# Six products of a vector with a matrix on TensorE, column by column, instead of as sums along rows on VectorE

### Which function is being tuned?

```python
def reference(x, Wq, bq, Wk, bk, Wv, bv, Wo, bo, W, b, lora_down, lora_up, down_aux, up_aux, c, wmod):
    # x (8, 2048, 512), c (8, 512), wmod (512, 6 * 512)
    mod = (silu(c) @ wmod).reshape(8, 6, 1, -1)
    sa, ca, ga, sb, cb, gb = (mod[:, i] for i in range(6))
    ga = (2 * (ga >= 0) - 1) * maximum(abs(ga), 0.25)          # gb alike
    h = layernorm(x) * (1 + ca) + sa
    x = x + ga * window_attention(h, Wq, bq, Wk, bk, Wv, bv, Wo, bo)   # one head in windows of 128, step 64
    h = layernorm(x) * (1 + cb) + sb
    return x + gb * (h @ (W + up_aux @ lora_up @ lora_down @ down_aux).T + b)
```

### Which lines change?

VectorE's sums go, and with them the row of silu(c) that ScalarE and TensorE made for them. The weight is loaded untransposed. TensorE multiplies each 128x128 block of it, as the stationary operand, with one column of `silu_c` (`mod_sums`): 4 x 4 matmuls of one moving column in plain fp32 for each of the six products, and VectorE copies the four result columns out of PSUM (`take_mod`). CA and SA are made before the first transposes, GA ahead of the last value weights, GB in step -2, CB ahead of the first scores, SB behind the bias row product. The loads of the next part of the weight wait for TensorE's sums instead of VectorE's. The gate rows and their copies on ScalarE and VectorE move behind the sums that they need.

```diff
-    wmod_t = wmodT.rearrange("(k c p) i -> k p c i", c=CH, p=P)
+    wmod_t = wmod.rearrange("(c p) (k m) -> k p c m", p=P, m=D)
...
                     if j == 1:
-                        sp.wait_ge(mod_made, summed[CA])
+                        sp.wait_ge(mod_summed, nth[CA])
                         load_mod(GA, stage[:, 0])
...
-                sp.wait_ge(mod_made, summed[GA])
+                sp.wait_ge(mod_summed, nth[GA])
                 load_mod(GB, stage[:, 0])
...
-                sp.wait_ge(mod_made, summed[GB])
+                sp.wait_ge(mod_summed, nth[GB])
                 load_mod(CB, stage[:, 0])
...
-                sp.wait_ge(mod_made, summed[CB])
+                sp.wait_ge(mod_summed, nth[CB])
                 load_mod(SB, stage[:, 0])
...
-                sp.wait_ge(mod_made, summed[SB])
+                sp.wait_ge(mod_summed, nth[SB])
                 sp.dma_start(r2_row[:], b.partition_broadcast(P)).then_inc(in_b, 16)
...
+                def mod_sums(kind, weight, o):
+
+                    pe.wait_ge(silu_step, 3)
+                    pe.wait_ge(in_mod[kind], 16)
+                    for k in range(CH):
+                        for c in range(CH):
+                            last = pe.matmul(o[:, k:k + 1], weight[:, c, chunk(k)], silu_c[:, c:c + 1], start=c == 0,
+                                             stop=c == CH - 1)
+                    last.then_inc(mod_summed, 1)
+
                 def value_weights(j):
...
                     for n in range(CH):
+                        if j == 0 and vo_banks[n] is bank_o:
+                            pe.wait_ge(mod_taken, nth[SA])
                         last = three(vo_banks[n][:], lambda w: vo_w[:, w, j, chunk(n)], lambda w: ff_w[:, w, j, :],
                                      j == 0, j == CH - 1)
                         if j == CH - 1:
...
-                    if j == 0:
-
-                        pe.wait_ge(silu_rep_made, 1)
-                        for k in range(CH):
-                            last = pe.transpose(bank_t1[:, chunk(k)], silu_rep[:, k, :], ident[:])
-                        last.then_inc(silu_row_made, 1)
...
                     last.then_inc(made, 1)
-                pe.wait_ge(silu_taken, 1)
+                mod_sums(CA, stage[:, 0], bank_o[:, CH:2 * CH])
+                mod_sums(SA, stage[:, 1], bank_o[:, 0:CH])
                 transpose_n1(0)
                 transpose_n1(1)
 
@@ -404,8 +408,9 @@
                 transpose_n1(3)
 
                 pe.wait_ge(kap_taken, 2)
+                mod_sums(GA, stage[:, 0], bank_u[:, 0:CH])
+                value_weights(3)
                 row_from(ga_rep, bank_u, rep_made, ROW_GA, row_made)
-                value_weights(3)
 
...
                         row_from(z_rep, bank_t2, z_rep_made, 1, z_row_made)
+                        pe.wait_ge(vog_made, 1)
+                        mod_sums(GB, stage[:, 0], scores[:, 0:CH])
...
                         pe.wait_ge(vog_lo, CH)
                         values(0)
+                        pe.wait_ge(mod_taken, nth[GB])
+                        mod_sums(CB, stage[:, 0], scores[:, 0:CH])
                     t = s
                     if has(t):
                         pe.wait_ge(u_lo, t // GROUP * GROUP + GROUP)
                         if t == 0:
-                            pe.wait_ge(vog_made, CH)
+                            pe.wait_ge(mod_taken, nth[CB])
                         at, q = t % RING * P, t % GROUP * P
                         for k in range(CH):
                             last = three(scores, lambda w: uT[:, w, t // GROUP % 2, k, q:q + P],
...
                         row_product(bv_rep, lambda w, j: ff_w[:, w, j, :], bank_y[:], bvo_made)
+                        pe.wait_ge(row_taken, ROW_GB)
+                        mod_sums(SB, stage[:, 0], bank_o[:, 0:CH])
+                        pe.wait_ge(mod_taken, nth[SB])
                         ff_weights(0)
                         ff_weights(1)
                     for t in values_at(s):
...
-                        act.wait_ge(one_added, 1)
-                        act.wait_ge(mod_made, summed[SA])
+                        act.wait_ge(mod_taken, nth[SA])
...
-                act.wait_ge(silu_step, 3)
-                repeat(silu_rep, silu_c[:]).then_inc(silu_rep_made, 1)
...
-                act.wait_ge(silu_row_made, 1)
-                high(silu_row[:], bank_t1[:], silu_taken)
...
-                act.wait_ge(gate_step, 8)
-                act.wait_ge(wo_lo, 3)
-                repeat(gb_rep, gate_c[:]).then_inc(rep_made, 1)
...
                     if s == -2:
                         act.wait_ge(z_row_made, 1)
                         high(z_row[:], bank_t2[:], z_row_taken)
+                        act.wait_ge(gate_step, 8)
+                        act.wait_ge(wo_lo, 3)
+                        repeat(gb_rep, gate_c[:]).then_inc(rep_made, 1)
...
-                        act.wait_ge(mod_made, summed[SB])
+                        act.wait_ge(mod_summed, nth[SB])
                         high(bvo_row, bank_y[:], bvo_taken)
...
-                def modulation(kind, src):
-
-                    dve.wait_ge(in_mod[kind], 16)
-                    for k in range(CH):
-                        dve.tensor_tensor_reduce(src[:, k, :], src[:, k, :], silu_row[:], 1.0, 0.0, ALU.mult, ALU.add,
-                                                 modc[:, kind, k:k + 1]).then_inc(mod_made, 1)
-
-                def add_one(kind):
-                    dve.wait_ge(mod_made, summed[kind])
-                    dve.tensor_scalar(modc[:, kind, :], modc[:, kind, :], 1.0, None, ALU.add).then_inc(one_added, 1)
+                def take_mod(kind, src):
+                    dve.wait_ge(mod_summed, nth[kind])
+                    if kind in (CA, CB):
+                        dve.tensor_scalar(modc[:, kind, :], src, 1.0, None, ALU.add).then_inc(mod_taken, 1)
+                    else:
+                        dve.tensor_copy(modc[:, kind, :], src).then_inc(mod_taken, 1)
 
                 def gates(kind, before):
 
                     g = modc[:, kind, :]
-                    dve.wait_ge(mod_made, summed[kind])
...
-                dve.wait_ge(silu_taken, 1)
-                modulation(CA, stage[:, 0])
-                add_one(CA)
                 first_variances()
                 low_m(0)
...
                 low_m(2)
                 low_m(3)
+                dve.wait_ge(mod_summed, nth[SA])
+                take_mod(CA, bank_o[:, CH:2 * CH])
+                take_mod(SA, bank_o[:, 0:CH])
                 low_vo(0)
-                modulation(SA, stage[:, 1])
                 low_vo(1)
                 normalise1(2)
...
-                dve.wait_ge(one_added, 1)
+                dve.wait_ge(mod_taken, nth[SA])
                 dve.tensor_tensor(z_ca[:], z_cols, modc[:, CA, :], ALU.mult).then_inc(z_step, 1)
-                dve.wait_ge(mod_made, summed[SA])
...
                 dve.reduce_sum(kap_parts[:, 1:2], z_ca[:], AX_X).then_inc(z_step, 1)
-                modulation(GA, stage[:, 0])
                 low_vo(2)
-                gates(GA, 0)
-                dve.wait_ge(gate_step, 4)
-                dve.wait_ge(wo_lo, 1)
-                dve.tensor_copy(ga_rep, gate_c[:].unsqueeze(2).broadcast_to([P, CH, P])).then_inc(rep_made, 1)
                 normalise1(3)
                 low_vo(3)
...
                 variance1(GROUP + 1)
-                modulation(GB, stage[:, 0])
-                gates(GB, 4)
+                take_mod(GA, bank_u[:, 0:CH])
+                gates(GA, 0)
+                dve.wait_ge(gate_step, 4)
+                dve.wait_ge(wo_lo, 1)
+                dve.tensor_copy(ga_rep, gate_c[:].unsqueeze(2).broadcast_to([P, CH, P])).then_inc(rep_made, 1)
                 dve.wait_ge(lora_hi, 1)
...
                     if s == -2:
-                        modulation(CB, stage[:, 0])
-                        add_one(CB)
+                        take_mod(GB, scores[:, 0:CH])
+                        gates(GB, 4)
                     if s == 0:
                         dve.wait_ge(lora_hi, 2)
                         mid_band = slice(BAND, 2 * BAND)
                         low(lora_out[mid_band], up_raw[mid_band], lora_out[mid_band], lora_split)
+                        take_mod(CB, scores[:, 0:CH])
...
                     if s == 0:
                         low_values(0)
-                        modulation(SB, stage[:, 0])
+                        take_mod(SB, bank_o[:, 0:CH])
...
-        "wmodT": host(np.asarray(L0_wmod).T),
+        "wmod": host(L0_wmod),
```

More of the change, by code:

```diff
@@ L28, with adaln_block_program @@
 FIRST = 4 - T1
-def adaln_block_program(nc, x, wq_wk, wv_wo, wmodT, wT, bias_cols, bo, b, down_cols, down_aux, up_cols,
+def adaln_block_program(nc, x, wq_wk, wv_wo, wmod, wT, bias_cols, bo, b, down_cols, down_aux, up_cols,
                         up_auxT, c_cols, out):
@@ L36, in adaln_block_program @@
     N = S // P
-    KINDS = wmodT.shape[0] // D
+    KINDS = wmod.shape[1] // D
```

(24 more changed lines are left out.)

### What does the profiler show before the change?

One profiled execution on the slowest core, in us unless ns is written; L12 is line 12 of the kernel. 1 busy time (PEld: TensorE's weight loads), 2 busy tenths in 40 slices (PEclk: granted clock), 3 DMA queues, 4 the chain that ended last, 5 costly groups with the idle time before them and its releaser, 6 DMA issues.

```text
span 269.4 us, 3899 instructions; the slowest of 8 cores (267.1 to 269.4 us)
## 1 busy us (share of the span) xinstructions
PE 245.7 (91%) x1244; PEld 202.6 (75%) x1244; DVE 213.3 (79%) x528; ACT 144.4 (54%) x388; POOL 128.1 (48%) x126
## 2 busy tenths in 40 slices
PE   6798779898098979999999999999999999999994
PEld 6587557576086858788888888888888888888874
DVE  1588899989989988988798978878675758786754
ACT  3633785397054577465573838374353634637332
POOL 2031053299318698381917355372532606633660
PEclk9799799999779999999999999999999999999999
DMA  5999948850251010101010100101011010110112
GB/s 116 320 305 249 344 127 198 310 195 0 43 190 39 4 19 22 39 4 39 0 43 0 39 12 29 39 1 41 1 39 39 2 39 0 41 40 0 39 43 78
DMA packets 10680, 21.07 MB, mean 78 GB/s; under 512 B 1294, under 2 KB 1550, under 8 KB 10660
## 3 DMA queue, kind: packets, MB, share of 16 engines
q1 hardware_dynamic: 10372, 20.82, 24.8%
q10 hardware_dynamic: 288, 0.01, 0.1%
HBM read 16.63 MB, written 4.19 MB: 77 GB/s over the span
## 4 chain that ended last, share of the span: by engine, by line
PE 58%; DVE 18%; DMA 11%; ACT 4%; issue 4%; POOL 3%; SPq 0%; DVEq 0%; ACTq 0%
DVE stage L812 7%; DMA x_sb<-wv_wo 5%; PE bank_v L310 5%; PE bank_v L311 5%; PE bank_v L312 5%; PE bank_o L312 4%; PE bank_o L310 4%; PE bank_o L311 4%; DMA x_sb<-wq_wk 3%; PE bank_s L310 3%; PE bank_s L312 3%; PE bank_s L311 3%; DMA stage<-wmodT 3%; PE bank_y L310 3%; PE bank_t L518 3%
## 5 line engine op out<-in xcount | busy, mean ns | idle before, releaser
L577 ACT ACTIVATE h<-bank_t,modc 128x128 f32<-128x128 f32 x116 | 43.5, 458 | 13.3 <-PE bank_t L322 11.7
L1075 POOL TENSOR_TENSOR h2T<-h,h2T 128x512 fp32r<-128x512 f32 (+1 forms) x16 | 19.6, 1228 | 48.9 <-ACT h2T L569 48.9
L1075 POOL TENSOR_TENSOR hT<-h,hT 128x512 fp32r<-128x512 f32 (+1 forms) x20 | 24.7, 1240 | 24.1 <-ACT hT L569 24.1
L748 ACT ACTIVATE soft<-bank_s,neg_max 64x128 f32<-64x128 f32 x64 | 22.6, 356 | 21.0 <-DVE neg_max L1021 20.8
L569 ACT ACTIVATE pT<-bank_s 128x256 fp32r<-128x256 f32 x16 | 6.1, 384 | 41.2 <-PE bank_s L495 41.2
L812 DVE CUSTOM_DVE_ANT_0 stage<-stage,r_row 128x512 f32<-128x512 f32 x24 | 27.2, 1187 | 0.8 <-DMA stage<-wmodT 0.7
L310 PE MATMUL bank_v<-vo_w,hT 128*128 128x512 f32 x68 | 26.7, 392 | 0.0
L311 PE MATMUL bank_v<-vo_w,hT 128*128 128x512 f32 x68 | 26.6, 392 | 0.0
L312 PE MATMUL bank_v<-vo_w,hT 128*128 128x512 f32 x68 | 26.5, 390 | 0.0
L310 PE MATMUL bank_s<-hT,uT 128*128 128x256 f32 x64 | 19.4, 303 | 7.1 <-DVE uT L927 7.1
L1079 POOL TENSOR_TENSOR rstd<-ve,minus_half 128x1 f32<-128x1 f32 x12 | 7.7, 644 | 35.8 <-DVE ve L773 35.8
(11 more groups left out here) (261 smaller groups left out, 711.6 us busy)
## 6 DMA issues: line engine op xcount, KB each, us to landing
stage<-wmodT SPq DMA_DIRECT2D x6, 1024.0 KB, 9.6
x_sb<-x SPq DMA_DIRECT2D x16, 256.0 KB, 6.5
out<-x_sb SPq DMA_DIRECT2D x15, 256.0 KB, 2.0
x_sb<-wv_wo SPq DMA_DIRECT2D x4, 512.0 KB, 13.3
x_sb<-wq_wk SPq DMA_DIRECT2D x3, 512.0 KB, 9.2
stage<-wT SPq DMA_DIRECT2D x1, 1024.0 KB, 10.7
x_sb<-wq_wk SPq DMA_DIRECT2D x2, 256.0 KB, 4.5
r_row<-bo SPq DMA_DIRECT2D x1, 256.0 KB, 8.6
```

The costliest lines, as they stand in the source:

```text
L577: last = act.activation(dst[:, k, :], src[:, chunk(k)], ACT.Identity, bias=modc[:, bias, k:k + 1], scale=modc[:, scale, k:k + 1])
L748: last = act.activation(dst[rows, keys], scores[rows, keys], ACT.Exp, bias=neg_max[rows, half + w:half + w + 1], scale=SCALE, accum_out=su ...
L1075: return pool.tensor_tensor(dst, src, high.bitcast(F32), ALU.subtract)
```

### How fast was the old version?

| | before |
|---|---|
| median of 3 runs | 272.56 us (271.08 to 285.68) |
| the profiled execution's own time | 271.27 us |
| its span, slowest core (cores 267.1 to 269.4) | 269.4 us |
| granted TensorE clock, mean by core | 0.968 to 0.981 |
| TensorE busy | 245.7 us (91%) |
| VectorE busy | 213.3 us (79%) |
| ScalarE / GpSimd busy | 144.4 us (54%) / 128.1 us (48%) |
| VectorE's 24 sums for the products | 27.2 us, mean 1187 ns, median 685 ns, longest 6700 ns |
| TensorE busy in 100 to 180 us | 79.65 of 80 us |

### What was expected?

TensorE, nearly always busy from about 90 us, was taken to bound the kernel. Up to the first attention product, +3.1, +0.5, +1.5, -4.6, -1.5 and +2.5 less about 2.5 gave -1.0 us: 271.5 us, range 265.5 to 277.0.

### Did it help?

New time over old: 1.0684, so slower.

| | before | after |
|---|---|---|
| median | 271.82 us (4 runs, from 270.84) | 290.75 us (4 runs, 288.74 to 294.13) |
| ratio | | 1.0684 (95%: 1.055 to 1.082) |
| profiled execution, its span | 271.27, 269.4 us | 289.07, 287.2 us |
| TensorE busy, idle | 245.7, 23.7 us | 274.9, 12.3 us |
| granted clock, slowest core | 0.975 | 0.947 |

The kernel became 6.8% slower.

The account below looks back on a forecast made before the run.

Parts of the forecast that it names:

- The price of a pass: On TensorE, 0.07 us for each fp32 pass; 2.5 us taken for each product, all six 13 to 21 us.
- The clock: Scores behind the fifth product, ahead of attention, no longer run at half clock: -1.5 us.
- way to the other side: Passes of 0.11 us add 6 us and single columns lower the clock behind them: about 279 us; chance 0.15.
- The waits that vanish: Products fall into TensorE's waits of 2.38 and 7.11 us; at the sixth, about 2.5 us of softmax waits vanish.

### Why was the prediction wrong?

It forecast 271.5 us, within 2%; measured were 290.75 us, 6.8% slower. The main cause: the six products take 21 us of TensorE at its full clock and drop that clock for the work around them, and TensorE is the engine whose order of work sets the end. With one matmul of 4 columns in place of the 16 of each product, which leaves out most of each sum, and everything else of the change kept, the kernel took 272.2 us, ratio 1.0056. By stage, the forecast put the first value weights 3.1 us later than before, and they came 8.3 us later; it put the scores 0.5 us later, and they came 12.2 us later; it put the first attention product 1 us earlier, and it came 17.5 us later.

In the profiled spans the 17.8 us are: TensorE busy 274.9 instead of 245.7 us (+29.2), idle 12.3 instead of 23.7 us (-11.4). By an estimate the +29.2 are about 21 us of products (six times 3.5) and about 8.5 us of clock: 1 - 0.947 of 287.2 us is 15.2 us, before it was 1 - 0.975 of 269.4 us, 6.7 us. The kernel was indeed bound by TensorE from some 100 us on, and what was lost ahead of it stayed lost to the end.

**The price of a pass: mis-sized.** It took 0.07 us for each fp32 pass, from one lone matmul of two passes that were followed by other work after 0.14 us, and 2.5 us for each product. A product takes 3.5 us, 0.11 us a pass. The lone matmul had its first weight load done under the transposes ahead of it. The two weight loads stand in the trace of before:

```profile
L397 PEld LDWEIGHTS bank_u<-kap_parts,ones x2: 190/191/192, 37.2 to 37.3; 128*128 128x128 f32 x2
```

In the single records they begin 110 ns apart, and that distance, not the matmuls' own, is what a row of them repeats. It gave 0.11 us as a bound, in its range of 13 to 21 us for the six, and then priced all by a value near the other end. That step alone is 6 us: with it the forecast would have been 277.5 us, about 2% slower and just outside its own range.

**What sets the pass: not asked.** With 64 moving columns instead of one a product took the same 3.6 us; with each matmul cut into two of 64 stationary columns, 64 passes took 3.69 us as 32 had taken 3.63. So the length of a pass is that of the load of its 128 stationary columns, 57 ns for each 64, with 1 column streaming or with 64. The Trainium skill's page "TensorE: Matmul & The Clock Gate", section "LDWEIGHTS (loading the stationary operand)", gives the columns over 1.2 as the nanoseconds of a load and says that they count and not the rows. An estimate by that rule is 107 ns for 128 columns and 53 for 64; the traces agree, with 109 to 112 and 55 to 59 ns. A product of a vector with a matrix that makes the matrix stationary therefore pays for loading all of it, twice in fp32.

**The clock: the sign was wrong.** It booked -1.5 us, since the scores would no longer follow a pause and so not run at half clock, and named the fall of the clock behind single columns only as the way to the other side, priced together with longer passes at about 279 us. Measured: inside the first block the granted clock fell to 0.50, and CA and SA took 9.65 us instead of 7.0; behind them the transposes and the first value weights ran at it, and the stretches behind the other four blocks had 0.59, 0.59, 0.50 and 0.71. The scores stood in the one with 0.50, so they ran at half clock as before, now behind a product instead of a pause. TensorE had no gap longer than 0.34 us before those falls, so a busy engine is no guard. With 64 equal columns in each pass, the same number of passes and the same result, the clock stayed at 0.994 to 1.000 and the kernel took 281.07 us, 9.7 us less. The Trainium skill's page "TensorE: Matmul & The Clock Gate", section "Part 1: The HAM clock gate", tells that the state of rest is the lower clock and that activity releases it. The low stretch behind the 7.11 us pause of the kernel before (0.59 in 73 to 78 us) agrees with that; in the changed kernel the clock fell while the profile showed the engine busy, so the busy share does not tell whether the clock holds.

**The waits that vanish: too many.** Its sum let the products hide 14.5 us in waits of TensorE (15 us of work for a net of +0.5, before the clock). The idle time fell by 11.4 us in all. That VectorE is then off the path was right: it was idle for half of the first third. Yet its freed time alone bought the slowest core nothing. In the run with one matmul for each product the scores started at 73.08 us against 73.49 before, and two things had taken the place of the removed sums. First, the load of GA's weight waits until CA is summed, and the queue behind it with it. VectorE had summed CA at 19.3 us; TensorE gets to it only after its products of the query and key weights, at 26 us. The last value-weight load went out at 27.7 instead of 20.8 us, and TensorE waited 4.2 us for a small factor in the same queue. Only the cores that reach CA late, at 24.1 us or later, wait this long (3.6 to 4.8 us); the three that reach it by 22.4 us do not wait and took 261.2 to 261.4 us, where the kernel before took 267.1 to 269.4 us. With only the first two products cut to one matmul each (287.02 us) the cores part in the same way: 274.2 to 277.2 us where the wait is 1.1 us or less, 281.3 to 285.6 us where it is 3.7 us or more. With that one load moved behind the others, the kernel with one matmul for each product took 264.41 us instead of 272.2, 2.4% less than the kernel before. How much of this is VectorE's freed time is open, as the same move was not tried on the kernel before. Second, the place of VectorE's 6.70 us sum is a costly one for other work too: GpSimd was busy all the time beside it, and without the sums what VectorE does there takes longer than before. Its timeline in the run with one matmul each:

```profile
64.56 1.79 DVE L982 CUSTOM_DVE_ANT_0 junk<-x_sb,z_row,kap 128x512 f32<-128x512 f32 x1
...
66.53 1.63 DVE L808 TENSOR_SCALAR n<-x_sb,mv,rstd 128x512 f32<-128x512 f32 x1
...
69.36 1.72 DVE L982 CUSTOM_DVE_ANT_0 junk<-x_sb,z_row,kap 128x512 f32<-128x512 f32 x1
```

Before, the first form took 0.81 us at 71.25 us and the second 0.54 at 72.24, when GpSimd had finished. TensorE's scores then wait 3.70 us for VectorE's copy of CB, which stands behind these. The Trainium skill's page "SBUF — State Buffer", section "SBUF: two separate sides", tells of one pair of ports that VectorE (in a two-port mode, or with two SBUF inputs against a GpSimd operation that reads SBUF) and GpSimd hold only in turn, the other being blocked for a whole instruction. The longer times beside a busy GpSimd agree with it; that the ports are the reason is not shown, as no run here separated them from others. The order of the load queue showed only where products were cut short: with all products whole, the same edit left the profiled execution at 290.27 us, beside 289.07.

**What held.** The added work lands on the engine that sets the end, it partly falls into waits, and the strongest way to the other side named both real causes; it was given 0.15, and its 279 us lay outside the stated range of 265.5 to 277.0.

### What carries over to other kernels?

A matrix as the stationary operand with one moving column costs the load of its columns, 0.11 us for each 128x128 block and pass here, and it lets TensorE's clock fall although the engine shows as busy; price both before moving a small product onto an engine that sets the end. Take the price of a stream of instructions from the distance of the slower of its two parts (here the weight loads), never from one lone instance whose first part was hidden. When a sum moves to an engine that reaches it later, look at which loads wait for it and what is queued behind them. And look at every core: where half of them wait and half do not, the slowest one alone hides what a change is worth.

### What did the runs show of the hardware?

The granted clock fell to its lower level inside a stretch of 64 back-to-back records of one moving column, with TensorE busy in every microsecond of it; 64 moving columns in the same places held it at 0.994 to 1.000 in the profiled execution, above the kernel before with its 0.975. Weight loads of equal size followed each other in about 57 ns (64 columns) and 110 ns (128 columns), but a change between 64 and 128 stationary columns set the next load 153 to 207 ns off, so that halving half of the loads saved next to nothing (3.49 us a block beside 3.63).
